# A DLRM tower on one core: all small tables loaded ahead, and one-hot columns of the start shared between VectorE and ScalarE

## The diff under test

All eleven raw tables get a place of their own, each at the address of its later low part (`raws` and the `table_lo` tensors share their memory), and are loaded one after another without waits. The ids of tables 6 to 10, the gathered ids of later tiles and the weights are issued behind them and the dense rows. ScalarE builds the second half of the columns of tables 1, 3, 5, 7 and 9 of the first macro tile: four Abs of (id - row), then one Relu of 1 - that. In the start the halves rotate through five buffers instead of two. `BEGUN` becomes 26, 22, then six times 31, so six gathers instead of three are left to the last macro tile.

```diff
-    BEGUN = [23, 22, 32, 32, 32, 32, 32, 32]
+    BEGUN = [26, 22, 31, 31, 31, 31, 31, 31]
+    START_HOTS = 5
+    ACT_HOTS = [2 * j + 1 for j in range(1, NS, 2)]
+    def hot_place(number):
+        return number % START_HOTS if number < 2 * NS else number % HOTS
...
+        with nc.sbuf_tensor("raws", [VK, NS, VC, D], F32) as raws:
+            pass
         table_lo = [sb(f"table_lo{j}", [VK, VC, D], F32R) for j in range(NS)]
...
+        table_raw = [raws[:, j] for j in range(NS)]
+        HOT = HALF * MACRO
+        hot_buffers = [h[:] for h in hot]
+        for i in range(START_HOTS - HOTS):
+            home = hots_start[0:VK, P * F + i * HOT:P * F + (i + 1) * HOT]
+            hot_buffers.append(home.rearrange("k (c b) -> k c b", c=HALF))
...
             def load_weights():
-                sp.wait_ge(hi_ready, 6)
-                sp.wait_ge(lo_ready, 6)
...
             def load_table(j):
-                if raw_use[j] > 0:
-                    sp.wait_ge(hi_ready, raw_at.index(raw_at[j]) + 1)
-                    sp.wait_ge(lo_ready, raw_at.index(raw_at[j]) + 1)
...
-            for j in range(RAWS):
+            for j in range(NS):
                 if j < IDS:
                     load_ids_all(0, j)
                 load_table(j)
...
             for t in range(TILES):
                 load_dense(0, t)
+            for j in range(IDS, NS):
+                wait_hots(0, j - IDS)
+                load_ids_all(0, j)
             load_ids(TILES, B // P, ids_loaded[1])
-            for j in range(IDS, NS):
-                if IDS < j <= IDS + NS - RAWS:
-                    load_table(RAWS + j - IDS - 1)
-                sp.wait_ge(hot_ready, 2 * (j - IDS + 1))
-                load_ids_all(0, j)
             load_weights()
...
+            def build_hot(j):                       # ScalarE
+                number = hot_number(0, j, 1)
+                act.wait_ge(ids_all_loaded[j % IDS], 16 * (j // IDS + 1))
+                wait(act, act_hot_ready, ACT_HOTS.index(number))
+                for c in range(HALF):
+                    last = act.activation(distance[:, c, :], ids_all[0:VK, j % IDS, :], ACT.Abs,
+                                          bias=minus_row[0:VK, HALF + c:HALF + c + 1])
+                last.then_inc(distances_ready, 1)
+                wait_hot_read(act, hot_ahead(number))
+                act.wait_ge(distances_ready, ACT_HOTS.index(number) + 1)
+                act.activation(hot_buffers[hot_place(number)], distance, ACT.Relu, bias=1.0,
+                               scale=-1.0).then_inc(act_hot_ready, 1)
...
             for j in range(NS):
-                act.wait_ge(raw_loaded[raw_at[j]], 32 * (raw_use[j] + 1))
-                copy(table_hi[j][:], table_raw[raw_at[j]]).then_inc(hi_ready, 1)
+                act.wait_ge(raw_loaded[j], 32)
+                copy(table_hi[j][:], table_raw[j]).then_inc(hi_ready, 1)
                 if j > 1:
                     pick(-1, j - 2)
+                if hot_number(0, j, 1) in ACT_HOTS:
+                    build_hot(j)
```

More of the change, by code:

```diff
@@ L94, in start_use, with hot_number, hot_ahead @@
         return j - EARLY - NS
+    START_HOTS = 5
+    ACT_HOTS = [2 * j + 1 for j in range(1, NS, 2)]
+    def hot_number(m, j, h):
+        return m * 2 * NS + 2 * j + h
+    def hot_place(number):
+        return number % START_HOTS if number < 2 * NS else number % HOTS
+    def hot_ahead(number):
+        return max((n for n in range(number) if hot_place(n) == hot_place(number)), default=None)
     def x_end(m, t):
@@ L123, in dlrm_kernel @@
     LAYER_TICKS = sum(len(fs) > 1 for fs in pair_banks) + KC + N1 * KC + N2 * (N1 - 1)
-    BEGUN = [23, 22, 32, 32, 32, 32, 32, 32]
+    BEGUN = [26, 22, 31, 31, 31, 31, 31, 31]
     FREE = 4
-    assert len(BEGUN) == NM and sum(BEGUN) + 3 == NM * GATHERS
+    assert len(BEGUN) == NM and sum(BEGUN) + 6 == NM * GATHERS
     def ticks_of(step):
@@ L167, in dlrm_kernel @@
         rows = [sb(f"rows{t}", [P, 1 + NG, D]) for t in range(TILES)]
+        with nc.sbuf_tensor("hots_start", [P, MACRO * F], F32R) as hots_start:
+            pass
         x = sb("x", [D, MACRO, F])
@@ L186, in dlrm_kernel @@
         row_f = sb("row_f", [P, VC])
+        minus_row = sb("minus_row", [P, VC])
         ids_all = sb("ids_all", [P, IDS, MACRO], I32)
         hot = [sb(f"hot{i}", [VK, HALF, MACRO], F32R) for i in range(HOTS)]
-        RAW = VC * D
-        x1_flat = x[:, P:, :].rearrange("d b f -> d (b f)")
-        h1_stage = stage[:, 0:2 * N1 * MACRO]
[L193 to L201, removed]
+        table_raw = [raws[:, j] for j in range(NS)]
[4 more added lines that the diff above has]
+            hot_buffers.append(home.rearrange("k (c b) -> k c b", c=HALF))
+        assert (START_HOTS - HOTS) * HOT <= P * F and HOT <= P * F
+        distance = x[0:VK].rearrange("k b f -> k (b f)")[:, 0:HOT].rearrange("k (c b) -> k c b", c=HALF)
+        h1_stage = stage[:, 0:2 * N1 * MACRO]
         w1a_raw = h1_stage[:, 0:H1]
         w1b_raw = h1_stage[:, H1:2 * H1]
-        w2_raw = h1_stage[:, RAW:2 * RAW].rearrange("p (c n) -> p c n", c=N1)
+        w2_raw = h1_stage[:, 2 * H1:2 * H1 + N1 * H2].rearrange("p (c n) -> p c n", c=N1)
         w1p_raw = stage[:, 2 * N1 * MACRO:].rearrange("p (c n) -> p c n", c=KC)
@@ L215, in dlrm_kernel @@
         weights_loaded = sem("weights_loaded")
-        raw_loaded = [sem(f"raw_loaded{i}") for i in range(RAWS)]
+        raw_loaded = [sem(f"raw_loaded{j}") for j in range(NS)]
         loads_begun = sem("loads_begun")
@@ L229, in dlrm_kernel @@
         hot_ready = sem("hot_ready")
+        act_hot_ready = sem("act_hot_ready")
+        distances_ready = sem("distances_ready")
+        minus_row_ready = sem("minus_row_ready")
         hot_read = sem("hot_read")
@@ L250, in x_slots, with hot_done, wait_hot_read @@
             return x[:, t * P:(t + 1) * P, s0:s1]
+        def hot_done(number):
+            if number in ACT_HOTS:
+                return act_hot_ready, ACT_HOTS.index(number) + 1
+            return hot_ready, number + 1 - sum(n < number for n in ACT_HOTS)
         def tail_done(m, q):
             return (last_tail_filled, q + 1) if is_last(m) else (tail_filled, m * T_USES + (q + 1))
+        def wait_hot_read(eng, number):
+            if number is None:
+                return
+            m, j, h = number // (2 * NS), number // 2 % NS, number % 2
+            if h == 0:
+                eng.wait_ge(hot_read, m * NS + j + 1)
+            elif m == 0:
+                eng.wait_ge(x_filled, x_before(0, start_use(j) + 1))
+            else:
+                eng.wait_ge(x_filled, x_before(m - 1, x_use(m - 1, "table", j) + 1))
         def wait_tail_moved(eng, m, q):
@@ L291, in load_table, with wait_hots @@
             def load_table(j):
-                if raw_use[j] > 0:
-                    sp.wait_ge(hi_ready, raw_at.index(raw_at[j]) + 1)
-                    sp.wait_ge(lo_ready, raw_at.index(raw_at[j]) + 1)
                 src = tables[SELECTED[j]].rearrange("(k c) d -> k c d", c=VC)
                 for part in TABLE_PARTS:
-                    sp.dma_start(table_raw[raw_at[j]][part], src[part]).then_inc(raw_loaded[raw_at[j]], 16)
+                    sp.dma_start(table_raw[j][part], src[part]).then_inc(raw_loaded[j], 16)
+            def wait_hots(m, j):
+                for h in range(2):
+                    sp.wait_ge(*hot_done(hot_number(m, j, h)))
             load_ids(0, TILES, ids_loaded[0])
-            for j in range(RAWS):
+            for j in range(NS):
                 if j < IDS:
@@ L318, in next_inputs @@
                 for j in range(IDS):
-                    sp.wait_ge(hot_ready, (m - 1) * (2 * NS) + 2 * ((j + IDS if j + IDS < NS else j) + 1))
+                    wait_hots(m - 1, j + IDS if j + IDS < NS else j)
                     load_ids_all(m, j)
@@ L329, in next_inputs @@
                 for j in range(IDS, NS):
-                    sp.wait_ge(hot_ready, m * (2 * NS) + 2 * (j - IDS + 1))
+                    wait_hots(m, j - IDS)
                     load_ids_all(m, j)
@@ L404, in select @@
                 for c in range(VC):
+                    number = hot_number(m + 1, j, c // HALF)
                     if c % HALF == 0:
-                        pe.wait_ge(hot_ready, (m + 1) * (2 * NS) + (2 * j + c // HALF + 1))
-                    v = hot[c // HALF][:, c % HALF, :]
+                        pe.wait_ge(*hot_done(number))
+                    v = hot_buffers[hot_place(number)][:, c % HALF, :]
                     first = pe.matmul(bank, table_hi[j][:, c, :], v, start=(c == 0), stop=False)
@@ L654, in pick @@
                 if isinstance(m, int) and m < 0:
-                    if j == NS - RAW // MACRO:
-                        act.wait_ge(lo_ready, RAWS)
                     m, k = 0, start_use(j)
@@ L736, in macro_tile @@
                 transposes(m, 0, 2)
-                if not before:
-                    act.wait_ge(lo_ready, NS)
                 join(m, 1, 0)
```

(19 more changed lines are left out.)

## The computation

```python
e = stack([tbl_f[ids[:, f]] for f in range(26)], axis=1)        # 2048 x 26 x 128
combined = concat([dense[:, None, :], e], axis=1)               # 27 vectors of 128 a sample
interactions = einsum('bfd,bgd->bfg', combined, combined)       # all dot products of pairs
z = concat([dense, interactions[upper triangle]], axis=1)       # 128 + 351
h = concat([z, dense], axis=1)                                  # 607
h = maximum(h @ W_top1 + b_top1, 0)                             # 512
h = maximum(h @ W_top2 + b_top2, 0)                             # 256
y = h @ W_top3                                                  # 2048 x 1
```

## Where the time went without the edit

| | |
|---|---|
| time, median of 3 runs | 450.63 us (448.66 to 450.96) |
| time of the profiled execution | 448.31 us |
| its span | 446.4 us |
| TensorE (PE) busy | 407.8 us, 91% |
| VectorE (DVE) busy | 316.5 us, 71% |
| ScalarE (ACT) busy | 243.5 us, 55% |
| GpSimd (POOL) busy | 248.4 us, 56% |
| granted TensorE clock | 1.0 of full speed |

### One profiled run, no edit

How to read it: one execution, slowest core, us unless ns; L and a number is a source line. 1 busy time by engine, 2 the same in 40 slices (tenths; PEclk the granted TensorE clock), 3 DMA queues, 4 the chain that set the end, 5 groups by cost and what they waited for, 6 DMA issues and landing times.

```text
span 446.4 us, 9453 instructions
## 1 busy us (share of the span) xinstructions
PE 407.8 (91%) x3496; PEld 387.0 (87%) x3496; DVE 316.5 (71%) x990; ACT 243.5 (55%) x551; POOL 248.4 (56%) x247
## 2 busy tenths in 40 slices
PE   1766799989999999999999899999999999998987
PEld 1655699979998899979998899988999799988976
DVE  4999598886677867777677858677677866744351
ACT  3352668384545745384554745466452945459462
POOL 5777355565664766566665666655566566651000
PEclk9999999999999999999999999999999999999999
DMA  6999423425333182322323163331523343110000
GB/s 187 250 247 249 109 63 89 86 56 73 80 82 78 42 104 61 76 71 57 93 70 81 41 88 81 73 77 51 98 66 74 52 83 80 48 35 13 1 2 0
DMA packets 25406, 36.46 MB, mean 82 GB/s; under 512 B 6197, under 2 KB 19645, under 8 KB 25362
## 3 DMA queue, kind: packets, MB, share of 16 engines
q1 hardware_dynamic: 17682, 20.13, 22.4%
q0 software_dynamic: 7680, 15.74, 14.2%
HBM read 35.84 MB, written 0.01 MB: 80 GB/s over the span
## 4 chain that ended last, share of the span: by engine, by line
PE 73%; DVE 14%; issue 5%; ACT 5%; DMA 1%; SPq 1%; DVEq 0%
PE gram_ps L426 22%; PE x_ps L408 16%; PE x_ps L409 14%; DVE hot L879 10%; PE tail_ps L466 5%; PE tail_ps L467 5%; PE tail_ps L468 5%; PE x_ps L389 4%; ACT x L640 3%; PE tail_ps L459 2%; DVE pairs L856 2%; DMA x<-in_tbl_dram 1%; ACT pairs L640 1%; DVE table_lo L859 1%; ACT gram L640 1%
## 5 line engine op out<-in xcount | busy, mean ns | idle before, releaser
L356 POOL DMA_INDIRECT rows<-in_tbl_dram,ids_sb x240 | 247.6, 1032 | 155.7 <-PE x_ps L408 55.6
L879 DVE TENSOR_SCALAR hot<-ids_all,row_f 125x256 fp32r<-125x256 int32 x704 | 211.8, 370 | 48.9 <-PE x_ps L409 43.6
L408 PE MATMUL x_ps<-hot,table_hi 125*128 125x256 f32 x704 | 177.2, 289 | 29.9 <-DVE hot L879 14.8
L409 PE MATMUL x_ps<-hot,table_lo 125*128 125x256 f32 x704 | 171.6, 281 | 0.0
L408 PEld LDWEIGHTS x_ps<-hot,table_hi 125*128 125x128 f32 x704 | 133.1, 189 | 37.3 <-issue 20.0
L409 PEld LDWEIGHTS x_ps<-hot,table_lo 125*128 125x128 f32 x704 | 133.3, 189 | 0.0
L426 PE MATMUL gram_ps<-x 128*108 128x108 f32 x1024 | 108.3, 259 | 0.9 <-issue 0.5
L426 PEld LDWEIGHTS gram_ps<-x 128*108 128x108 f32 x1024 | 102.9, 175 | 2.0 <-ACT x L640 0.6
L640 ACT ACTIVATE picked<-x_ps 128x256 f32<-128x256 f32 x88 | 33.6, 381 | 98.7 <-PE x_ps L409 98.2
L640 ACT ACTIVATE gram<-gram_ps 44x208 f32<-44x208 f32 (+3 forms) x136 | 45.9, 337 | 26.7 <-PE gram_ps L426 23.1
L640 ACT ACTIVATE x<-picked 128x768 f32<-128x768 f32 (+1 forms) x32 | 51.7, 1617 | 0.0
(11 more groups left out here) (74 smaller groups left out, 341.0 us busy)
## 6 DMA issues: line engine op xcount, KB each, us to landing
ids_all<-in_selected_ids_dram SPq DMA_DIRECT2D x88, 128.0 KB, 4.8
rows<-in_tbl_dram,ids_sb POOLq DMA_INDIRECT x240, 2.6
x<-in_tbl_dram SPq DMA_DIRECT2D x7, 448.0 KB
stage<-in_tbl_dram SPq DMA_DIRECT2D x3, 448.0 KB
rows<-in_r_dense_features_dram SPq DMA_DIRECT2D x16, 64.0 KB, 3.4
stage<-in_W_pairs_dram SPq DMA_DIRECT2D x1, 702.0 KB
stage<-in_W_dense_dram SPq DMA_DIRECT2D x2, 256.0 KB
stage<-in_W_dram SPq DMA_DIRECT2D x1, 512.0 KB
```

Source lines behind the costliest of these rows:

```text
L356: pool.indirect_dma_start(out=rows[t][:, slot, :], out_offset=None, in_=tables[GATHERED[slot - 1]], in_offset=bass.IndirectOffsetOnAxis(ap ...
L408: first = pe.matmul(bank, table_hi[j][:, c, :], v, start=(c == 0), stop=False)
L409: last = pe.matmul(bank, table_lo[j][:, c, :], v, start=False, stop=(c == VC - 1))
L879: last = dve.tensor_scalar(hot[h][:, c, :], ids_all[0:VK, j % IDS, :], row, None, ALU.is_equal)
```

## Forecast, written ahead of the run

The prediction took the start to be bound by gapless VectorE work, then by late ids of table 6 in the full load queue. It put the start's end 4.0 us later and summed 450.6 + 3.8 to about 454.4 us, range 448.0 to 457.5.

## Timing with the edit

Slower: a run takes 1.3% more time than it did.

| | before | after |
|---|---|---|
| time, median of 10 runs each | 451.2 us (447.64 to 453.51) | 456.88 us (455.34 to 458.83) |
| ratio to before | | 1.0127, 95% interval 1.0093 to 1.0161 |
| time of the profiled execution, span | 448.31, 446.4 us | 457.16, 455.4 us |
| VectorE busy, ScalarE busy | 316.5, 243.5 us | 311.2, 256.8 us |
| granted TensorE clock, mean | 1.0 | 0.988 |

The change made the kernel 1.3% slower: 5.7 us by the medians. VectorE has 5 us less to do, ScalarE 13 us more.

The account below looks back on a forecast made before the run.

Parts of the forecast that it names:

- What is issued last lands last: Full load queue at the start: table 6's ids, now behind tables 8 to 10 and dense rows, land at about 35.7 us.
- VectorE stands 7 us: Start, before table 6's comparisons: VectorE could begin at 28.7 instead of 29.58 us, but waits 7 us for the ids.
- The start ends 4.0 us later: After the ids, three whole-table comparisons (7.2), two halves (2.4), four low parts (4.6): start ends at about 49.9 us.
- The later work only follows, and the gather counts bring little: After the start: TensorE is 97% to 98% busy, so gather counts bring little; three more last-tile gathers may cost a little.
- The sum, 454.4 us: Whole kernel: 450.6 + 3.8, about 454.4 us, range 448.0 to 457.5; slower given 0.55.
- The way to the other side: Start: table 6's ids overtake the tables, start ends 3.3 us sooner, late ids take back 1: about 448.0 us; faster 0.25.

Follow-up runs that it names:

- the two that fed TensorE: Changed kernel plus extra identity products on TensorE in the start: with the load order of before 454.96 us (ratio 1.0123), with the changed order 460.63 us (1.0250).

## Afterwards

### Why the prediction was right, and what it left out

The main cause of the loss is the order of the loads. The ids of table 6 were issued behind the tables 8 to 10 and the dense rows in a queue that was already full, landed 18.8 us after their issue, and VectorE stood 6.45 us for them; its work of the start ended at 51.34 us instead of 45.87. With the old order alone put back the stand was 0.49 us, VectorE's start ended at 45.38 us, and the loss went from 1.27% to 0.70%. Two other pairs of kernels differ in the order alone: with all halves on VectorE the old order took the loss from 1.62% to 0.83%, and with the old gather counts from 1.66% to 0.68%. So the order costs 0.6 to 1.0%, 2.6 to 4.4 us; in the first pair the intervals just overlap, in the other two they are apart. A second cause, which the prediction did not have, is a shift of addresses: 32 bytes more ahead of the ids and the column buffers made the kernel before 0.46% slower by themselves. About 0.5% more is shown (0.93% with order, halves and gather counts all undone, less the shift); in the traces it lies ahead of VectorE's low part of the dense rows in the first tile (an instruction that comes once in each macro tile), and its parts were not separated.

Point by point:

- **What is issued last lands last.** The prediction read this from two landings and put the ids at 35.7 us, from the bytes ahead of them and the rate of the queue. VectorE began on them at 36.54, and in three other runs with that order at 35.14, 35.32 and 35.55. The Trainium skill's page "DMA: Bandwidth & Descriptors", section "Queues, rings and completion order", says that each DMA engine takes the descriptors of a ring in order; the trace agrees, with 18.82 us from issue to landing for the ids behind the tables.
- **VectorE stands 7 us.** It stood 6.45, and that the two are so close is partly luck: the ids came 0.8 us later than assumed, and VectorE was done with what lay before them 1.4 us later, at 30.10 instead of 28.7. The prediction allowed 0.9 us of saving up to table 6; there was none, the low part of table 6 began at 28.87 us against 28.45. ScalarE's high parts came late: VectorE waited for them 6.3 us in all, against 2.3 before. A half cost ScalarE 1.70 + 1.06 us, near the 2.6 us assumed.
- **The start ends 4.0 us later.** In the profiled executions it was 5.47. This term was too small: the ids came 0.8 us later than assumed, and behind them VectorE waited 0.56 us more for a high part. By the chain of waits that wait hangs on the clock, though no run tested this alone: after 7.24 us without work TensorE's products were 0.21 us apart instead of 0.12, at a granted clock of 0.50 from 35 to 40 us, and ScalarE, which took their results, came late. The Trainium skill's page "TensorE: Matmul & The Clock Gate", section "Part 1: The HAM clock gate", says that the clock has two levels, 1.2 and 2.4 GHz, and that activity brings the upper one; the trace agrees, with 0.50 behind the stand.
- **The later work only follows, and the gather counts bring little.** The counts indeed made little difference: with the old ones the changed kernel took 456.06 us, ratio 1.0166 (1.0126 to 1.0206), an interval that overlaps that of the change (1.0093 to 1.0161). But the later tiles did not only follow: from that low part of the first to that of the seventh they took 1.44 us more, and the forecast had no term for this. The unused tensor of 32 bytes showed where it comes from: 1.85 us over the same tiles, without any other change, and also 1.85 in the changed kernel with the old gather counts; the new counts give back 0.4 of it. Nor does VectorE's end of the start alone set what follows: with the old load order put back it came 0.5 us sooner than before, and the first tile's low part of the dense rows 2.1 us later, at a granted clock of 0.75 from 40 to 60 us.
- **The sum, 454.4 us.** It was 456.88, in the range; 5.7 us more by the medians, where 3.8 were forecast. (The sum adds 3.8 to the time of before, and its own term for the start was 4.0; it does not say where 0.2 went.) The direction came from the queue, which was rightly read; the size missed the addresses, about 2.1 us, and made the start's delay 1.5 us too small. That the time still fell into the range does not confirm these terms.
- **The way to the other side,** ids that overtake the tables, for about 448.0 us (its terms, 3.3 us gained and 1 lost, give 448.3), did not happen. Even with the ids of table 6 in time the change gained nothing: with the old load order VectorE waited for ScalarE's high parts instead, 2.33 us for that of table 8, after ScalarE itself had stood 2.16 us for the ids of table 7; the clock fell to 0.50 from 40 to 45 us, and the kernel took 452.47 us. The five halves moved to ScalarE brought 0.13 to 0.35% in three pairs of kernels, each within overlapping intervals.

What stays open: why 32 bytes matter, and whether it is the ids or the columns that feel them; what TensorE's low clock costs alone, since the products that kept it up held TensorE beyond the stand (454.96 and 460.63 us); and the price of the places and five buffers, within the 0.5% that is left in the start.

### What to carry to other kernels

A load that is let go early takes its bytes out of the same queue: where the DMA engines are full, list what is issued ahead of the next thing that an engine will wait for, and divide those bytes by the measured rate. Work taken off an engine brings little while the loads that feed it come no sooner: here five halves moved away from VectorE measured 0.13 to 0.35%, within overlapping intervals. And a new small tensor can move the large ones behind it: time the kernel before with an unused tensor of that size, before the rest of the change is blamed or praised.

### What the runs showed of the hardware that was not expected

- 32 bytes a partition ahead of the ids and the column buffers cost 0.46% (0.26 to 0.65%), with the same instructions: products of 288 and 281 ns instead of 285 and 280.
- The kernel before took 448.15 to 449.18 us in executions with a mean granted clock of 0.999 to 1.0, 449.8 to 450.8 at 0.995 and 0.996, and mostly 451 to 452 at 0.991 and 0.992, on the same three chips: most of its spread goes with TensorE's clock. The changed kernel and all its variants but the two that fed TensorE never had more than 0.996, nor had the kernel before with the unused tensor.
- An fp32 product of 128 columns of the identity showed as two instructions, 0.113 us apart (12.45 us for 110).
